# A ring of 24 gathered tiles, gathers further ahead in the second loop, and part of the first half's work behind the placing

**Trace summary.** The page is one execution under the profiler, slowest core; times in us unless marked ns, Lnnn a source line. Parts: engine busy times, 40 slices in busy tenths (PEclk is TensorE's granted clock), DMA queues, the critical chain, the costliest instruction groups (busy, mean ns, idle before and its releaser), DMA issues.

```text
span 390.3 us, 8183 instructions
## 1 busy us (share of the span) xinstructions
PE 309.6 (79%) x2281; PEld 278.1 (71%) x2281; DVE 221.3 (57%) x808; ACT 147.8 (38%) x435; POOL 241.7 (62%) x237
## 2 busy tenths in 40 slices
PE   2553999998967899997852888999887799998960
PEld 2443999998766788876741776888676699798850
DVE  6680684222183888886595559898838722431213
ACT  2452484544414323223560332323246554343420
POOL 3207577777786787782436377777755377777750
PEclk9999999999969999999995899999999999999995
DMA  8626678776572322233037432322233676976615
GB/s 212 130 107 186 192 241 257 224 223 196 160 238 86 103 65 89 66 95 96 18 126 244 146 97 60 93 66 89 86 118 108 211 231 206 303 203 202 204 51 168
DMA packets 44201, 58.52 MB, mean 150 GB/s; under 512 B 6776, under 2 KB 38016, under 8 KB 44160
## 3 DMA queue, kind: packets, MB, share of 16 engines
q1 hardware_dynamic: 37120, 41.75, 36.7%
q0 software_dynamic: 5888, 12.07, 9.8%
q10 hardware_dynamic: 1152, 4.19, 2.9%
HBM read 46.58 MB, written 11.40 MB: 149 GB/s over the span
## 4 chain that ended last, share of the span: by engine, by line
PE 35%; POOL 23%; DVE 13%; DMA 12%; issue 8%; ACT 7%; SPq 0%; ACTq 0%; POOLq 0%; DVEq 0%
PE bank L577 14%; POOL kv L471 8%; POOL xs L440 8%; PE bank L605 8%; DMA xs<-rows_scr,row_from 6%; POOL y_scr L448 6%; PE bank L637 5%; PE bank L522 2%; PE bank L589 2%; ACT rows L754 2%; DMA y_scr<-y_sb,row_i 2%; DVE at_lane L1003 2%; DMA back<-y_scr 2%; DVE xn L900 2%; DVE hid L1029 1%
## 5 line engine op out<-in xcount | busy, mean ns | idle before, releaser
L577 PE MATMUL bank<-xs_t,w_up 128*128 128x128 f32 x1104 | 148.7, 285 | 9.8 <-DVE hid L1029 6.0
L577 PEld LDWEIGHTS bank<-xs_t,w_up 128*128 128x128 f32 x1104 | 138.0, 199 | 18.0 <-DVE hid L1029 7.3
L448 POOL DMA_INDIRECT y_scr<-y_sb,row_i x92 | 91.5, 995 | 50.8 <-ACT y_sb L780 33.0
L440 POOL DMA_INDIRECT xs<-rows_scr,row_from x92 | 90.2, 980 | 50.8 <-issue 22.3
L1029 DVE TENSOR_TENSOR hid<-silu,bank 128x384 f32<-128x384 f32 x92 | 50.6, 550 | 93.9 <-PE bank L577 91.8
L605 PE MATMUL bank<-w_sb,hid 128*128 x552 | 79.2, 280 | 3.9 <-DVE own L1104 1.8
L605 PEld LDWEIGHTS bank<-w_sb,hid 128*128 128x128 f32 x552 | 69.4, 193 | 6.4 <-issue 5.1
L768 ACT ACTIVATE silu<-bank 128x384 f32<-128x384 f32 x92 | 45.2, 491 | 58.9 <-PE bank L577 56.3
L776 ACT ACTIVATE xs_t<-bank 128x128 f32<-128x128 f32 x92 | 25.4, 276 | 50.7 <-PE bank L589 50.7
L637 PE MATMUL bank<-kv,consts_sb 128*128 128x288 f32 x128 | 38.0, 419 | 6.3 <-POOL kv L471 5.7
L589 PE MATMUL bank<-consts_sb,xs 128*128 128x128 f32 x92 | 27.0, 294 | 18.9 <-DMA xs<-rows_scr,row_from 18.7
(11 more groups left out here) (103 smaller groups left out, 297.6 us busy)
## 6 DMA issues: line engine op xcount, KB each, us to landing
w_up<-in_L_ffn_w_dram SPq DMA_DIRECT2D x184, 176.0 KB
rows_scr<-rows ACTq DMA_DIRECT2D x8, 512.0 KB, 4.1
back<-y_scr SPq DMA_DIRECT2D x16, 256.0 KB, 4.3
xs<-rows_scr,row_from POOLq DMA_INDIRECT x92, 3.5
y_scr<-y_sb,row_i POOLq DMA_INDIRECT x92
x_sb<-in_L_attn_x_dram SPq DMA_DIRECT2D x4, 256.0 KB, 4.3
w_sb<-in_L_ffn_w_dram SPq DMA_DIRECT2D x2, 512.0 KB, 7.2
out_dram<-x_sb SPq DMA_DIRECT2D x8, 128.0 KB, 2.4
```

Of the source, the lines that this page charges most:

```text
L440: g.indirect_dma_start(xs[:, n % RING, :], None, rows_scr[b], bass.IndirectOffsetOnAxis(ap=row_from[:, b, j:j + 1], axis=0)).then_inc(xs_i ...
L448: g.indirect_dma_start(y_scr[b], bass.IndirectOffsetOnAxis(ap=row_i[:, b, j:j + 1], axis=0), y_sb[:, b, j, :], None).then_inc(y_out[b], 16)
L577: ins = pe.matmul(up_bank[:, c * P:(c + 1) * P], w_up[:, n % W_RING, w, c * P:(c + 1) * P], xs_t[:, n % XT_RING, :], start=True, stop=True)
```

**Starting point.**

| what | us |
|---|---|
| median of 3 runs | 392.69 |
| lowest and highest | 391.2, 396.78 |
| profiled execution: its time | 392.09 |
| profiled execution: its span | 390.3 |
| busy in the span: TensorE matmul | 309.6 |
| GpSimd | 241.7 |
| VectorE | 221.3 |
| ScalarE | 147.8 |

**Reference program.**

```python
x = x + 0.5 * ffn(layernorm(x))
x = x + attn(layernorm(x))      # 16 heads of 8, rotary, relu(q), relu(k)
x = x + 0.5 * ffn(layernorm(x))

# ffn: 8 experts, hidden size 352, top 2 of each token
scores = softmax(xf @ gate_w.T); _, sel = top_k(scores + expert_bias, 2)
order = argsort(sel.reshape(-1)); token_idx = order // 2
routed = xf[token_idx] * top_scores[order][:, None]
h = silu(routed @ w1[e]) * (routed @ w3[e])      # e: the row's expert
out = zeros_like(xf).at[token_idx].add(h @ w2[e])

# attn: running sums over the sequence
kv_cumsum = cumsum(K outer V); k_cumsum = cumsum(K)
out = (Q . kv_cumsum) / (Q . k_cumsum + 1e-6) @ wo
```

**Patch.** In the second loop the plan now asks in turn i for i // 2 gathers more than before, and the ring holds 24 tiles instead of 8; as before, no gather goes ahead of its batch's routing. Spreads have an entry of their own in the list, at the same place in the turn. In the part before the first loop, the normalising of batch 1's second half and both its logits steps move behind the placing of batch 0 (TensorE's transposes now wait tile by tile). At the end, half of the last loads of results is issued by ScalarE's queue. The two other expressions that change have the same values as before.

```diff
-RING = 8
+RING = 24
...
+    def tiles_fetched(r, i):
+
+        if r == 1:
+            return min(i + LEAD + 1 + max(0, i) // 2, RUN)
+        return min(i + LEAD + 1, RUN)
+
+    def products_spread(r, i):
+
+        return i - 1 if i < RUN else RUN
+
+    def spread(upto):
+
+        nonlocal spread_to
+        while spread_to < upto:
+            order.append(("spread", spread_to))
+            spread_to += 1
...
             order.append(("down", r, i))
-            fetch(min(r * RUN + i + LEAD + 1, (r + 1) * RUN))
+            spread(r * RUN + products_spread(r, i))
+            fetch(r * RUN + tiles_fetched(r, i))
...
     route(0, CHOOSE_A)
-    order += [("normalise", 1, 0), ("normalise", 1, 1)]
+    order += [("normalise", 1, 0)]
     for step in range(CHOOSE_B, PLACE_E + 1):
         route(0, step)
-        if step == PLACE_A:
-            order += [("logits", 1, 0), ("logits", 1, 1)]
+    order += [("normalise", 1, 1), ("logits", 1, 0), ("logits", 1, 1)]
     route(1, CHOOSE_A)
...
-        beside[NT + 1 + BACK + g, 1] = [lambda g=g: order.append(("combine", BATCH, g))]
+        beside[NT + 6 + g, 1] = [lambda g=g: order.append(("combine", BATCH, g))]
...
-                for i in range(GROUPS):
+                for i in range(GROUPS if s < BATCH + 1 else GROUPS // 2):
                     sp.dma_start(back[:, b, i * TG:(i + 1) * TG].rearrange("p t k d -> p (t k d)"),
...
-            at = [(s + 1) * NT + 4 + W_RING for s in range(BATCH)]
+            at = [(s + 1) * NT + BACK - 1 + W_RING for s in range(BATCH)]
...
-                pe.wait_ge(xn_ok[b], norm * TB + (h + 1) * HALF)
...
                 for t in range(HALF):
+                    pe.wait_ge(xn_ok[b], norm * TB + h * HALF + t + 1)
                     ins = pe.transpose(NORM_T[h][:, t * P:(t + 1) * P], xn[:, b, h * HALF + t, :], ident)
...
+            act.wait_ge(y_out[1], 16 * NT * 2)
+            for i in range(GROUPS // 2, GROUPS):
+                act.dma_start(back[:, 1, i * TG:(i + 1) * TG].rearrange("p t k d -> p (t k d)"),
+                              y_tok[1][:, i * TG * TW:(i + 1) * TG * TW]).then_inc(y_back[1][i], 16)
```

More of the change, by code:

```diff
@@ L106, in plan @@
     order = []
-    fetched, routed = 0, 0
+    fetched, routed, spread_to = 0, 0, 0
     def fetch(upto):
@@ L449, in spread_y @@
                                      y_sb[:, b, j, :], None).then_inc(y_out[b], 16)
[L451 to L455, removed]
             def rope_sum(b, c):
@@ L496, in _ @@
                     fetch(*args)
-                elif what == "down":
-                    turn(*args)
+                elif what == "spread":
+                    spread_y(*args)
                 elif what == "stage":
```

**Predicted.** The prediction expected a slower kernel because GpSimd, working in program order, does the extra gathers ahead of work others wait for. From 392.7 us it took off 2.2 (start), added 4 (attention) and 7.5 (last run): 402 us, range 395 to 406.

**Outcome.** The kernel now needs 2.6% more time.

The changed kernel took 402.42 us (median of 4, 401.24 to 404.99); ratio to the kernel before 1.0263, 95% interval 1.0211 to 1.0315: slower by 2.6%. The kernel before, timed again beside it, took 391.2 to 397.19 us in four runs, and the ratio goes by fast runs alone. The profiled execution of the changed kernel took 401.51 us.

The account below looks back on a forecast made before the run.

Parts of the forecast that it names:

- The start gains 2.2 us: Before the first loop: VectorE's 2.21 us idle until TensorE ranks the tokens goes, with second-half transposes behind the placing.
- Four doubled gathers ahead of key-value products cost 4 us: Second loop's attention, turns 2, 4, 6, 8: each costs 0.97 plus about 0.3 us, 5.1 us in all, 4 taken.
- Routing of batch 1 ends in turn 16: Last run, GpSimd: 25 instructions at 1.28 us precede spread 22, 32 us, so it starts at 342, not 326.6 us.
- Sync and VectorE wait in order behind that spread: Last run: first combine moves to about 351 us; weights from tile 31 and tile 29's product wait, TensorE stops until about 352.
- The loss of the last run is 7.5 us: After TensorE's stop, 15.5 turns at 2.12 us take 33 us; TensorE ends at 385 instead of 377.5 us.
- the 8.8 us read from the kernel before: Last run: first combine starts 8.84 us after spread 22, the distance in the kernel before, so at about 351 us.
- The split of the last loads is worth nothing: End of the kernel: two queues for the last loads gain nothing, as the combines after them take longer than their issue.

**Why the prediction was right, and where its terms were off.**

The forecast was 402 us, slower; measured were 402.42 us, ratio 1.0263 (1.0211 to 1.0315). The main cause is that GpSimd works in order and the gathers ahead were put before work that others wait for. Taken out of the changed kernel, with all the rest left, they give back 13.6 us (388.84 us, ratio 0.9897). Their two places were tested apart: without them in the attention turns the kernel took 396.3 us, without them in the last run 395.37 us. That is 6.1 and 7.1 us less than the changed kernel, 13.2 us together, so the two places account for all but 0.4 us. The spans of the single profiles add up less well (5.2 and 5.4 us, against 12.5 us without any gathers ahead); but these profiles differ by up to 0.9 us at the first up matmuls already, where the kernels are alike.

- **The start gains 2.2 us, as ranking no longer waits behind the second half's transposes.** Right: 2.4 us, seen at the first up matmuls (36.20 to 33.78 us). In the profiles of the six further kernels, all with the same start, they begin at 34.21 to 34.69 us, which makes the gain 1.5 to 2.0 us there. No kernel left out the new start alone.
- **Four doubled gathers ahead of key-value products cost 4 us, as some of the 5.1 us fall into waits.** The mechanism was right, the size low: 4.8 us between the traces, 1.2 us for each; next to nothing fell into waits. With doubled gathers the last seven starts of the product, three of the four doubled gathers between them, took 42.5 us, and 38.7 us without.
- **Routing of batch 1 ends in turn 16, eight of its gathers go out at once, ten more before spread 22 (the last of batch 0), and 25 instructions make 32 us.** This step was miscounted. In the plan routing ends in turn 17; nine gathers in a row went out, beginning with gather 23, and nine more and the six spreads 16 to 21 came before spread 22. These 24 instructions took 30.5 us.
- **Sync and VectorE wait in order behind that spread, so TensorE stops in turn 30 until about 352 us.** The mechanism was right: TensorE stood 12.36 us, until 350.52 us. Counted from gather 23, which the attention had delayed, it started again after 38.1 us, not the 42 us of the forecast. With Sync's load of the results and VectorE's combines nine turns later, and the gathers as they were, it did not stop and the kernel took 391.67 us. With the combines alone later it still stopped, for 13.24 us, and the kernel took 403.01 us: moving VectorE's wait alone is not enough.
- **The loss of the last run is 7.5 us.** Too large as it was meant, up to TensorE's last product but one: from gather 23 on it is 5.3 us. The spread was 1.5 us sooner than forecast, and the first combine came 6.2 us behind it instead of the 8.8 us read from the kernel before. Part of this was lost again at the half clock, which the forecast did not have: the turns left took 34.7 us instead of 33 us. From its restart to the next full tile of up matmuls alone TensorE took 2.93 us for work that takes 1.45 us at full speed (half of 1.34, 0.11 and 0.67), 1.5 us. The Trainium skill ("TensorE: Matmul & The Clock Gate", Part 1: The HAM clock gate) says that an idle TensorE falls to half its rate, 1.2 GHz. The trace agrees: 0.50 granted from 350.5 to 353.5 us, 1.00 from 320 to 338 us, before the stop.
- **The split of the last loads is worth nothing.** Nearly: with the last loads on one queue again, the time from the last spread to the end of the span is 10.9 us instead of 11.6 us, and the first combine starts 2.93 us after the first issue instead of 3.28 us. In the times it does not show (401.1 us against 402.42 us, with intervals that overlap). The Trainium skill ("Trainium Kernel Development and Optimization", Key Constraints) says that DMAs from the several issuing engines run on the same 16 DMA engines and that spreading the issue saves only the sequencer's time; the trace agrees on the issue time, 0.85 us instead of 1.76 us, with no sooner first combine; on which engines the loads ran it does not show.
- **Not foreseen:** the last spread started 0.9 us later behind its input than before (1.44 us after the copy's start, 0.55 before). It shows in the kernels with the gathers ahead in the attention, also with gather and spread in turns again in the last run (1.44 us), and not in those without them there, with or without the gathers ahead in the last run (0.55 us); why was not tested. With this and the later first combine, the end behind TensorE's last product but one, which the forecast left as it was, grew by 1.7 us.

So the total hit closely in part by luck, as terms erred against each other: attention and end were too small, the last run too large.

**What to carry to other kernels.**

Before issuing transfers ahead on an engine that works in order, list what it does next for others and count the instructions put before it: here each cost 1.25 to 1.28 us of delay, although the engine's busy time did not change. Then look for the fixed places at which other queues wait for the last of a batch, as a load of results in front of weights; prefetch deeper only if those places move as well. With the load and the combines moved, the same gathers ahead cost nothing in the last run: from the first gather of batch 1 to the end of the span it took 77.6 us, against 80.3 us before the change. Short waits for a few gathers (2.9 us in all) were cheaper than one stop of 12.4 us.

**What the runs showed of the hardware.**

After a stop of 11 to 12.4 us the granted clock stood at half for differing lengths in profiles of nearly the same program: 0.50 from 350.5 to 353.5 us in the changed kernel, and from 350.5 to 356.5 us in the same kernel with all its last loads on one queue, where the next tile of up matmuls took 2.77 us instead of 1.55 us. From the restart to TensorE's last product but one the second took 1.4 us more (36.16 against 34.72 us), though no instruction of TensorE between them was changed. A difference of that size between two kernels with such a stop is therefore not read from one profile of each.
